# A state-space and mixture-of-experts block: the norms' small operations, the relu, the softplus's -(1+e) and the skip change engines, two sums become accumulating DMAs

**Profile.** The page is one execution under the profiler, slowest core; times in us unless marked ns, Lnnn a source line. Parts: engine busy times, 40 slices in busy tenths (PEclk is TensorE's granted clock), DMA queues, the critical chain, the costliest instruction groups (busy, mean ns, idle before and its releaser), DMA issues.

```text
span 4945.0 us, 45551 instructions
## 1 busy us (share of the span) xinstructions
PE 4125.9 (83%) x13184; PEld 2397.2 (48%) x13184; DVE 4477.6 (91%) x5290; ACT 3561.6 (72%) x6434; POOL 3992.4 (81%) x2681
## 2 busy tenths in 40 slices
PE   3358888888888888888888888888888888888899
PEld 1125455455555455555455545455545545555555
DVE  4989999999999999999999999999999999999951
ACT  4667777777777777777787777788777777777653
POOL 3888888888888888888888888888888888888860
PEclk7669999999999999999999999999999999999999
DMA  4887778778778878778878778878777877777850
GB/s 137 177 170 166 161 170 176 167 165 170 162 166 176 173 161 173 165 163 172 175 162 173 164 160 174 175 167 171 163 162 170 178 168 166 165 161 164 174 111 9
DMA packets 262507, 801.34 MB, mean 162 GB/s; under 512 B 31264, under 2 KB 31536, under 8 KB 253552
## 3 DMA queue, kind: packets, MB, share of 16 engines
q0 software_dynamic: 156672, 604.05, 62.1%
q1 hardware_dynamic: 105584, 194.39, 13.4%
HBM read 176.52 MB, written 17.83 MB: 39 GB/s over the span
## 4 chain that ended last, share of the span: by engine, by line
DVE 26%; POOL 23%; issue 16%; ACT 12%; DMA 12%; PE 11%; SPq 0%; POOLq 0%; DVEq 0%; ACTq 0%
POOL hbuf L834 15%; DMA yacc<-hbuf 12%; DVE hbuf L712 11%; DVE dbu_ps L702 6%; DVE dtu L688 4%; PE f_ps L257 4%; ACT da L470 3%; POOL yacc L844 3%; PE r_ps L310 2%; PE r_ps L299 2%; DVE t_acc L670 2%; ACT dtu L590 2%; DVE dtu L751 2%; PE f_ps L291 1%; POOL o_n L867 1%
## 5 line engine op out<-in xcount | busy, mean ns | idle before, releaser
L834 POOL TENSOR_TENSOR hbuf<-hbuf,c_s 128x1024 f32<-128x1024 f32 x1024 | 2724.9, 2661 | 26.2 <-DVE hbuf L712 25.6
L712 DVE TENSOR_TENSOR_SCAN hbuf<-da,dbu_ps 128x512 f32<-128x512 f32 x2048 | 2377.6, 1201 | 181.8 <-DMA yacc<-hbuf 173.7
L470 ACT ACTIVATE da<-dt,vec 128x508 f32<-128x508 f32 x2048 | 1347.2, 708 | 22.2 <-DVE hbuf L712 21.3
L844 POOL DMA_DIRECT2D yacc<-hbuf x1024 | 907.0, 886 | 555.2 <-POOL hbuf L834 281.8
L257 PE MATMUL f_ps<-t_t,w_s 128*128 128x512 f32 x2048 | 1088.6, 667 | 297.3 <-DVE t_acc L670 273.4
L702 DVE TENSOR_TENSOR dbu_ps<-dtu,b_ps 128x512 f32<-128x512 f32 x2048 | 1315.6, 681 | 2.7 <-PE b_ps L252 0.7
L510 ACT ACTIVATE h<-f_ps,bn 128x512 f32<-128x512 f32 x1024 | 784.6, 769 | 678.5 <-PE f_ps L257 675.6
L291 PE MATMUL f_ps<-wo_s,h 128*128 128x256 f32 x4096 | 1041.8, 383 | 0.9 <-ACT h L510 0.9
L257 PE MATMUL f_ps<-h,w_s 128*128 128x512 f32 x2048 | 937.8, 595 | 27.9 <-DVE t_acc L670 27.1
L291 PEld LDWEIGHTS f_ps<-wo_s,h 128*128 128x128 f32 x4096 | 744.5, 192 | 195.8 <-issue 114.6
L257 PEld LDWEIGHTS f_ps<-t_t,w_s 128*128 128x128 f32 x2048 | 412.0, 208 | 809.4 <-issue 406.0
(11 more groups left out here) (87 smaller groups left out, 3390.3 us busy)
## 6 DMA issues: line engine op xcount, KB each, us to landing
yacc<-hbuf POOLq DMA_DIRECT2D x1024, 512.0 KB, 5.7
c_s<-c_hbm SPq DMA_DIRECT2D x512, 256.0 KB, 3.6
dt<-yacc POOLq DMA_DIRECT2D x32, 1024.0 KB, 10.0
dt<-zs POOLq DMA_DIRECT2D x32, 1024.0 KB, 10.1
x_in<-in_x SPq DMA_DIRECT2D x32, 512.0 KB, 6.0
t_acc<-in_x SPq DMA_DIRECT2D x32, 512.0 KB, 6.2
out_y<-t_acc SPq DMA_DIRECT2D x32, 512.0 KB, 5.8
w_s<-in_w SPq DMA_DIRECT2D x2, 2048.0 KB, 9.8
```

Source lines behind the costliest of these rows:

```text
L470: ins = act.activation(by_time(da[s % 2][:, d, :], 1), by_time(dt[par][:, d, :], 1), ACT.Exp, scale=a_neg[:, d, s:s + 1])
L712: dve.tensor_tensor_scan(hbuf[s % 2][:, c, :], da[s % 2][:, c, :], dbu_ps[:, c % 2, :], 0.0, ALU.mult, ALU.add).then_inc(scan_done, 1)
L834: pool.tensor_tensor(h, h, c, ALU.mult).then_inc(hp_done, 1)
L844: pool.dma_start(y, h, accum_op=ALU.add).then_inc(y_moved[half], 16)
```

**Starting point.**

- Time before, median of 3: 4946.81 us (4945.79 to 4953.83)
- Profiled execution, its time and its span: 4947.23 us, 4945.0 us
- Granted TensorE clock, mean: 0.94
- VectorE (DVE) busy: 4477.6 us, 91%
- TensorE (PE) busy: 4125.9 us, 83%
- GpSimd (POOL) busy: 3992.4 us, 81%
- ScalarE (ACT) busy: 3561.6 us, 72%
- DMA queue of GpSimd's accumulates, share of 16 engines' span: 62.1%

**Task.**

```python
x = x + conv(ln(x, 1e-6))          # conv is this block, with a norm at its end:
    xp, z = split(xr @ W_in.T)
    u = silu(causal_conv4(xp) + b_conv)
    dt_raw, Bm, Cm = split(u @ W_xproj.T)
    dt = softplus(dt_raw @ W_dt.T + b_dt)
    A = -exp(A_log)
    # along time, for each of 16 states s:
    h = h * exp(dt * A[:, s]) + dt * Bm[s] * u
    y = sum_s h * Cm[s]
    out = ((y + u * D_param) * silu(z)) @ W_out.T
    out = (out - mean(out)) / sqrt(var(out) + 1e-5) * gamma + beta
t = x
w = softmax(mean_over_batch(ln(t, 1e-5)) @ Wr + br)
t = t + sum_e w[e] * expert_e(ln(t, 1e-5))   # two hidden layers, batch norm and relu
```

**Patch.** The norm's scale and bias move from GpSimd to ScalarE (a logarithm and an exponential in place of the power), and the parts of the norms stand in other slots: LN_C in slots 2 to 4 in place of 13 and 14, its input loaded one slot earlier; LN_T's sums in slot 9 and the rest in slot 10. ScalarE reads each dt projection from PSUM once, with the bias, and takes the absolute value from that copy in SBUF. GpSimd makes relu and -(1+e) in slots 8 and 9, and the skip u*D in slot 13. GpSimd's two sums into `t_acc` become accumulating DMAs, and its product with gamma stands behind the slot's own product. TensorE's waits for `relu_done` become waits for `pre_copied`.

```diff
@@ -475,22 +474,33 @@
 
                 act.wait_ge(ln_summed[idx], TILES * (g + 1))
                 act.activation(ln_mean[:, idx, :], ln_sum[:, idx, :], ACT.Identity,
-                               scale=-1.0 / (DM * ROOT_DM)).then_inc(ln_centre[idx], 1)
+                               scale=-1.0 / DM).then_inc(ln_centre[idx], 1)
                 act.wait_ge(ln_centre[idx], g + 1)
                 for tile in range(TILES):
-                    ins = act.activation(by_tile(unused)[:, tile, :], tiles[:, tile, :], ACT.Square,
-                                         scale=1.0 / ROOT_DM, bias=ln_mean[:, idx, tile:tile + 1],
+                    ins = act.activation(unused[:, tile, :], tiles[:, tile, :], ACT.Square,
+                                         bias=ln_mean[:, idx, tile:tile + 1],
                                          accum_out=ln_var[:, idx, tile:tile + 1])
                 ins.then_inc(ln_spread[idx], 1)
 
+            def scale_and_bias(idx, g):
+                act.wait_ge(ln_spread[idx], g + 1)
+                act.activation(ln_tmp[:, idx, :], ln_var[:, idx, :], ACT.Ln, scale=1.0 / DM,
+                               bias=consts[:, idx, 0:1]).then_inc(ln_step[idx], 1)
+                act.wait_ge(ln_step[idx], 2 * g + 1)
+                act.activation(ln_scale[:, idx, :], ln_tmp[:, idx, :], ACT.Exp, scale=-0.5).then_inc(ln_step[idx], 1)
+                act.wait_ge(ln_step[idx], 2 * g + 2)
+                for tile in range(TILES):
+                    ins = act.activation(ln_bias[:, idx, tile:tile + 1], ln_mean[:, idx, tile:tile + 1], ACT.Identity,
+                                         scale=ln_scale[:, idx, tile:tile + 1])
+                ins.then_inc(ln_affine[idx], 1)
+
             def by_tile(a):
                 return a[:, :, :].rearrange("p c (h d) -> p (c h) d", d=DM)
 
-            def statistics(idx, g, tiles, unused):
+            def sums(idx, tiles, unused):
                 for tile in range(TILES):
-                    act.activation(by_tile(unused)[:, tile, :], tiles[:, tile, :], ACT.Identity,
+                    act.activation(unused[:, tile, :], tiles[:, tile, :], ACT.Identity,
                                    accum_out=ln_sum[:, idx, tile:tile + 1]).then_inc(ln_summed[idx], 1)
-                centre_and_spread(idx, g, tiles, unused)
 
             def exp_and_ln():
 
@@ -544,9 +554,8 @@
                 def softplus_parts(d):
                     b_dt = vec[:, V_BDT + d:V_BDT + d + 1]
                     act.wait_ge(dt_ps, DC * p + d + 1)
-                    act.activation(tmp[:, d, :], r_ps[:, :], ACT.Abs, bias=b_dt)
-                    act.activation(dt[1 - par][:, d, :], r_ps[:, :], ACT.Relu,
-                                   bias=b_dt).then_inc(relu_done, 1)
+                    act.activation(dt[1 - par][:, d, :], r_ps[:, :], ACT.Identity,
+                                   bias=b_dt).then_inc(pre_copied, 1)
 
                 def gate_z(d):
                     if d == 0 and project:
@@ -576,9 +585,9 @@
                     expert_part(s, 0)
                     if mix and s == 5:
                         copy_out(0)
-                    if mix and s == 9:
-                        act.wait_ge(t_ready, f + 1)
-                        statistics(LN_T, f, t_acc[1 - par], t_t[1 - par])
+                    if mix and s == 10:
+                        centre_and_spread(LN_T, f, t_acc[1 - par], o_n)
+                        scale_and_bias(LN_T, f)
                     decays(s, 1)
                     if project and s == 0:
                         copy_xt(1)
@@ -609,18 +618,22 @@
                     if project and s < DC:
                         first_tap(s)
                     if mix and s == 5:
-                        centre_and_spread(LN_O, f, o_n, t_t[1 - par])
+                        centre_and_spread(LN_O, f, o_n, by_tile(t_t[1 - par]))
+                        scale_and_bias(LN_O, f)
                     if mix and s == 6:
                         normalise(LN_O, f, o_n, o_n).then_inc(ln_out[LN_O], 1)
                     if project and s in (7, 8):
                         softplus_parts(2 * (s - 7) + 1)
                         n = s - 7
-                        e2, w2 = (a[:, 2 * n:2 * n + 2, :] for a in (tmp, log))
-                        act.wait_ge(relu_done, DC * p + 2 * n + 2)
+                        e2 = tmp[:, 2 * n:2 * n + 2, :]
+                        act.wait_ge(pre_copied, DC * p + 2 * n + 2)
+                        act.activation(e2, dt[1 - par][:, 2 * n:2 * n + 2, :], ACT.Abs).then_inc(abs_ready, 1)
+                        act.wait_ge(abs_ready, 2 * p + n + 1)
                         act.activation(e2, e2, ACT.Exp, scale=-1.0).then_inc(e_ready, 1)
-                        act.wait_ge(e_ready, 2 * p + n + 1)
-                        act.activation(w2, e2, ACT.Identity, scale=-1.0, bias=consts[:, 5, 0:1]).then_inc(w_ready, 1)
                     if mix and s == 9:
+                        act.wait_ge(t_ready, 16 * (f + 1))
+                        sums(LN_T, t_acc[1 - par], o_n)
+                    if mix and s == 10:
                         normalise(LN_T, f, o_n, t_acc[1 - par]).then_inc(ln_out[LN_T], 1)
                     if project and s == 10:
                         act.wait_ge(comp_ready, p + 1)
@@ -628,16 +641,13 @@
                     if mix and s == 13:
                         act.wait_ge(lg_step, LG_STEPS * f + 3)
                         act.activation(lg[:, :, :], lg[:, :, :], ACT.Exp).then_inc(sm_exp, 1)
-                    if project and s == 13:
-                        act.wait_ge(comp_added, 16 * (p + 1))
-                        for d in range(DC):
-                            ins = act.activation(yacc[1 - par][:, d, :], u[:, d, :], ACT.Identity,
-                                                 scale=vec[:, V_D + d:V_D + d + 1])
-                        ins.then_inc(skip_ready, 1)
-                    if ahead and s == 13:
+                    if ahead and s == 2:
                         act.wait_ge(x_loaded, 16 * (k + 3))
-                        statistics(LN_C, k + 2, x_in, t_t[par])
-                    if ahead and s == 14:
+                        sums(LN_C, x_in, by_tile(t_t[1 - par]))
+                    if ahead and s == 3:
+                        centre_and_spread(LN_C, k + 2, x_in, by_tile(t_t[1 - par]))
+                        scale_and_bias(LN_C, k + 2)
+                    if ahead and s == 4:
                         normalise(LN_C, k + 2, x_in, x_in).then_inc(ln_out[LN_C], 1)
                     if scan and s >= DS - 2:
                         gate_z(2 * (s - (DS - 2)) + 1)
...
@@ -810,21 +823,8 @@
 
         @block.gpsimd
         def _(pool):
-            def scale_and_bias(idx, g):
-                pool.wait_ge(ln_spread[idx], g + 1)
-                pool.tensor_tensor(ln_tmp[:, idx, 0, :], ln_var[:, idx, :], consts[:, 1 + idx, :], ALU.add)
-                pool.tensor_tensor(ln_tmp[:, idx, 1, :], ln_mean[:, idx, :], consts[:, 4, :],
-                                   ALU.mult).then_inc(ln_step[idx], 1)
-                pool.wait_ge(ln_step[idx], 2 * g + 1)
-                pool.tensor_tensor(ln_scale[:, idx, :], ln_tmp[:, idx, 0, :], consts[:, 0, :],
-                                   ALU.pow).then_inc(ln_step[idx], 1)
-                pool.wait_ge(ln_step[idx], 2 * g + 2)
-                pool.tensor_tensor(ln_bias[:, idx, :], ln_tmp[:, idx, 1, :], ln_scale[:, idx, :],
-                                   ALU.mult).then_inc(ln_affine[idx], 1)
-
             def body(k, par, project=False, scan=False, mix=False, experts=False):
                 p, f = k + 1, k - 1
-                ahead = project and not (isinstance(k, int) and k == NG - 2)
                 def product(g, s, half):
                     i, h = DS * g + s, hbuf[s % 2][:, two(half), :]
                     if half == 0:
@@ -860,40 +860,45 @@
                                    for c in (R_GAMMA, R_BETA))
                     if mix and s == 4:
                         pool.wait_ge(res_loaded, 16 * (f + 1))
-                        pool.tensor_tensor(t_acc[1 - par][:, :, :], t_acc[1 - par][:, :, :], beta,
-                                           ALU.add).then_inc(affine, 1)
-                    if mix and s == 7:
-                        pool.wait_ge(ln_out[LN_O], f + 1)
-                        pool.tensor_tensor(o_n[:, :, :], o_n[:, :, :], gamma, ALU.mult).then_inc(affine, 1)
-                    if mix and s == 8:
-                        pool.wait_ge(affine, 2 * f + 2)
-                        pool.tensor_tensor(t_acc[1 - par][:, :, :], t_acc[1 - par][:, :, :], o_n[:, :, :],
-                                           ALU.add).then_inc(t_ready, 1)
+                        pool.dma_start(t_acc[1 - par][:, :, :], beta, accum_op=ALU.add).then_inc(beta_added, 16)
+                    if project and s in (8, 9):
+                        r = dt[1 - par][:, two(s - 8), :]
```

(65 more changed lines are left out.)

**Outcome.** The edit cost 4.0% of the run time.

The changed kernel took 5144.06 us (median of 4, 5141.88 to 5150.47), the kernel before 4946.3 us beside it: a ratio of 1.0399, 95% interval 1.0386 to 1.0412. It is 4% slower, about 6 us for each of the 32 groups. The profiled execution has a span of 5140.5 us and a granted TensorE clock of 0.924.

What follows compares the result with a forecast made beforehand. VectorE was taken as the bound, 91% busy. Of 6.6 us a group recoverable, 4.5 recovered and 2.5 lost gave 2 us x 32 = 64 us, so 4883 us, range 4790 to 4990.

Steps and rivals of the forecast that it cites:

- VectorE is the bound: Whole span: VectorE is 91% busy and idles for little between 2000 and 2600 us.
- some 5 us a group of its waiting for the accumulating DMAs: VectorE's scans, before overwriting their state buffer, wait for the accumulating DMA of two slots ago: 5.0 us a group.
- 4.5 us a group of the recoverable waiting: VectorE's waits: of 6.6 us a group recoverable, 4.5 us expected recovered, against 2.5 us lost.
- The 6.6 us a group called recoverable: VectorE's idle time: 5.0 us a group for the accumulating DMAs, 1.6 us for the experts' matmuls.
- the added one-input passes at 1.3 us over 128x1024 and 0.7 us over half that: GpSimd: four added passes of each size, 8 us, priced from a 0.95 us fill and a 2.64 us two-input sum.
- the sign of the forecast: Whole kernel: faster, by 2 us x 32 = 64 us; chances faster 0.68, within 0.2% 0.09, slower 0.23.
- the issuing of the two sums by DMA at 1.8 us a group: GpSimd: issuing the two DMAs that replace its full-tile sums adds 1.8 us.
- 11.7 us of work and 5.2 us of waiting removed: GpSimd, per group: norms' operations and two full-tile sums, some 11.7 us busy, plus 5.2 us waiting for ScalarE, all removed.
- 7 us had been forecast: GpSimd's stream becomes about 7 us shorter, most of it in slots 4 to 9.
- the two added accumulating DMAs: DMA queue: two extra 0.5 MB accumulates stand ahead of those the scans wait for; no separate size given.
- VectorE's compensation would wait for -(1+e): Slot 9: GpSimd's -(1+e) follows the previous slot's product; 2.5 us a group lost, including collisions with the next product.
- The slower case that it named: GpSimd slots 8, 9, 13: one-input passes cost 2.64 us, 6 us more work a group, about 5045 us; slower overall 0.23.

**Why the prediction was wrong.**

The change makes the kernel 4.0% slower (5144.1 against 4946.3 us), and the main cause is the length of two of the passes that it gives to GpSimd. Relu over 128x1024 takes 2.93 us there, and the skip u*D over 128x512 takes 1.84 us. A kernel that leaves out relu and the factor D and puts another arithmetic form in their place, times and plus with constants, at 1.20 and 0.91 us, with nothing moved, no wait removed and no order changed, took 4917.8 us: 226 us less for 232 us less of GpSimd's busy time, and 24 us less than the kernel before (4942.2 us beside it). The lateness was paid by VectorE: over the span of the changed kernel it waited 183.5 us more than before, 138 us of this for GpSimd's -(1+e).

- *The prediction said that VectorE is the bound and that some 5 us a group of its waiting for the accumulating DMAs can be won by relieving GpSimd.* Right, as far as that wait goes. With only the norms' part of the change, and the softplus's passes and the skip left on ScalarE, the wait fell from 173.7 to 21.0 us over the span.
- *It said that 4.5 us a group of the recoverable waiting would come back as time.* Too much. With the norms' part alone the kernel took 4905.8 us, a gain of 40 us or 1.3 us a group: 109 us of the 153 us saved returned as VectorE's waits for the experts' matmuls (43.8 us more), for the routing's logits (34.3), for the projected rows (19.6) and for the decays (11.3). The 6.6 us a group called recoverable counted the wait for the experts' matmuls in, and that wait grew.
- *It estimated the added one-input passes at 1.3 us over 128x1024 and 0.7 us over half that, 8 us a group.* This is the step that failed, the term that was mis-sized, and with it the sign of the forecast. They took 14.7 us a group: two passes of -(1+e) at 1.19 us, near the estimate, two of relu at 2.93 and four of the skip at 1.84 (1.61 without the overlap of neighbours). The estimate was put between a fill (0.95 us) and a two-input sum (2.64 us) of the larger size, nearer the fill, and all passes of one size were given one price. The Trainium skill, page "GPSIMD Engine Reference", section 4.1, calls one-input elementwise work roughly line-rate. The form that multiplies and adds constants, at 1.19 us against the fill's 0.95, does not contradict that; relu, at 2.93 us, took longer than a two-input operation, and the measurement decides.
- *It put the issuing of the two sums by DMA at 1.8 us a group.* 46.8 + 36.5 us in 32 groups are 2.6 us. With the passes that makes 17.3 us a group added to GpSimd, against 11.7 us of work and 5.2 us of waiting removed. Its stream became no shorter, where 7 us had been forecast, and the new work stands packed in slots 8, 9 and 13.
- *It feared that the two added accumulating DMAs stand in the queue ahead of those that the scans wait for.* No loss of that kind showed: the kernel with the norms' part alone has both, and the scans waited 21.0 us in all.
- *It foresaw that VectorE's compensation would wait for -(1+e), and put 2.5 us a group on it.* The wait was there, 149.8/32 = 4.7 us, and relu stands in front of it: with relu back on ScalarE it fell to 12.0 us in all. The 2.5 us were too small: the working names the product of the slot before, and not relu. But this wait was only one place where the lateness showed and not the whole loss. With the skip alone back on ScalarE it stayed at 149.8 us while the time fell by 121 us. With -(1+e) put ahead of relu it fell to 95.3 us, the scans' wait rose from 145.5 to 300.1 us, and the time did not fall (5155.8 us).
- *The slower case that it named, one-input passes as dear as two-input ones, with 5045 us,* came closest in its mechanism, though its time lay outside the stated range. At the two-input price the passes would be 4 x 2.64 + 4 x 1.32 = 15.8 us a group, and they were 14.7, with -(1+e) cheap and the others dear. Each microsecond also cost more than it allowed: 6 us more work were to cost 3 us a group, and the measured 17.3 - 11.7 = 5.6 us more cost 6.2.

Moved back to ScalarE one at a time, -(1+e) returned 78 us for 76 us of GpSimd's busy time, relu 143 for 187 and the skip 121 for 207. These gains overlap: they add up to 342 us, while all three moved back together returned 238 us (5144.1 to 4905.8). So what one pass costs depends on what else makes GpSimd late, and the 226 us are shown for relu and the skip together, not divided between them. Why relu and the skip returned less than their busy time when moved, and nearly all of it when made short, stays open; whether ScalarE's added work is the reason was not tried by itself.

**What to carry to other kernels.**

Take the price of an operation on an engine from a row of that very operation and operand form, or let the range cover the spread that such prices have: relu and the times-plus form differ by a factor of 2.4 on the same tile here. Where one engine is late in a software pipeline, the wait that grew tells where the lateness is paid and not what makes it: here another order of the same passes took 54 us from one wait and added 155 us to another. GpSimd waited 145.8 us for VectorE in some slots while VectorE waited for it in others, so its busy share over the whole span (81% before and after) did not show that it was late. To look at an engine's work between two points where it must be on time is advice drawn from this, and not a thing that a run here tried. And a wait that can be removed is worth only what the next ones behind it leave, here 40 us of time for 153 us of waiting.

**What the runs showed of the hardware.**

On GpSimd the length of a one-input pass hangs on its arithmetic. Over 128x1024, max with a constant took 2.93 us and times-plus with constants 1.19 us. Over 128x512, multiplication by a value of each partition took 1.84 us and times-plus with constants 0.91 us. What is dear, the runs do not separate: in the first pair it can be the max or the form with one operation, in the second the value from SBUF or the form with one operation.

VectorE's compensation, with two inputs in SBUF, took 2.29 us at its shortest, in the changed kernel's first body, where GpSimd had nothing running beside it, and 4.43 us in the median group, where GpSimd begins a product just before it. The Trainium skill, page "SBUF — State Buffer", section "Who interferes with whom", says that an instruction of VectorE with two SBUF inputs contends with a GpSimd instruction that reads SBUF; the excess of 2.1 us, against 2.6 us for the product, agrees with that. It explains little of the loss: all 32 compensations together took 125.1 us before the change and 139.6 us after it.
